# Attention in pairs of heads, with row maxima split into bf16 parts from PSUM and the kept copies on ScalarE

## The edit

Events now go by pairs of heads (HB = 2, NB = 8 blocks) where they went by groups of four: maxima, split, turns, exponentials and values of a pair. The operands are still loaded, and the results kept and divided, by groups of four. A pair's maxima are held in one of two buffers; TensorE multiplies them by the identity into a PSUM slot, and the four VectorE operations of the split read and update them there. The copy "keep" runs on ScalarE. A split is placed among the next pair's maxima, the turns start three events in.

```diff
@@ -903,8 +903,10 @@
     SLOTS, NP, LAG = 3, 8, 3
-    LEAD, AHEAD = 2, 3
-    units, max_units, tokens = HG * NT, HG * tiles, tiles * P
+    SPLIT_AT, LEAD, AHEAD = 1, 3, 3
+    HB = 2
+    NB, per_group = H // HB, HG // HB
+    units, max_units, tokens = HB * NT, HB * tiles, tiles * P
     stack, a1 = area(0, [SLOTS, 2, HG, L], BF16)
     vaug, a2 = area(a1, [NT, H, 2 * DH])
@@ -920,20 +922,20 @@
-    events, later = [("max", 0, i) for i in range(max_units)] + [("split", 0, 0)], []
-    for g in range(NG):
-        if g:
-            later += [("split", g, 0)]
-        turns = [("turn", g, hh) for hh in range(HG)]
-        maxima = [("max", g + 1, i) for i in range(max_units if g + 1 < NG else 0)]
-        for i in range(max(len(maxima), LEAD + HG)):
+    events, later = [("max", 0, i) for i in range(max_units)], []
+    for b in range(NB):
+        turns = [("turn", b, hh) for hh in range(HB)]
+        maxima = [("max", b + 1, i) for i in range(max_units if b + 1 < NB else 0)]
+        for i in range(max(len(maxima), LEAD + HB)):
             later += maxima[i:i + 1]
-            if LEAD <= i < LEAD + HG:
+            if i == SPLIT_AT - 1:
+                later.append(("split", b, 0))
+            if LEAD <= i < LEAD + HB:
                 later.append(turns[i - LEAD])
-    n_first = later.index(("turn", 0, HG - 1)) + 1
+    n_first = later.index(("turn", 0, HB - 1)) + 1
     events += later[:n_first]
     later, n_exp, done, tail = later[n_first:], 0, 0, []
-    starts = [later.index(("turn", g, HG - 1)) + 1 for g in range(1, NG)]
+    starts = [later.index(("turn", b, HB - 1)) + 1 for b in range(1, NB)]
     def due(unit):
@@ -943,25 +945,32 @@
                 return a0 + -(-(a1 - a0) * (unit - u0) // (u1 - u0))
         return len(later)
-    for g in range(NG):
+    def ends_group(k):
+        return k % (NT * per_group) == NT * per_group - 1
+
+    for b in range(NB):
         for i in range(units):
-            events.append(("exp", g, i))
+            events.append(("exp", b, i))
             n_exp += 1
-            events += tail
-            tail = []
-            if n_exp > LAG and (n_exp - LAG) % HG == 0:
-                k = (n_exp - LAG) // HG - 1
+            events += tail[0:1]
+            tail = tail[1:]
+            if n_exp > LAG and (n_exp - LAG) % HB == 0:
+                k = (n_exp - LAG) // HB - 1
                 events.append(("value", k // NT, k % NT))
-            if n_exp > LAG + 1 and (n_exp - LAG - 1) % HG == 0:
-                k = (n_exp - LAG - 1) // HG - 1
+            if n_exp > LAG + 1 and (n_exp - LAG - 1) % HB == 0:
+                k = (n_exp - LAG - 1) // HB - 1
                 events.append(("value_end", k // NT, k % NT))
-                if k % NT == NT - 1:
-                    events.append(("keep", k // NT, 0))
-                    tail = [("den", k // NT, 0)]
+                if ends_group(k):
+                    tail = [("keep", k // NT // per_group, 0), ("den", k // NT // per_group, 0)]
             upto = due(n_exp)
             events += later[done:upto]
             done = upto
-    events += [("value", NG - 1, NT - 1), ("value_end", NG - 1, NT - 1), ("keep", NG - 1, 0), ("den", NG - 1, 0)]
+    finished = {(kind, e[1], e[2]) for e in events for kind in (e[0],) if kind in ("value", "value_end")}
+    for k in range(NB * NT):
+        for kind in ("value", "value_end"):
+            if (kind, k // NT, k % NT) not in finished:
+                events.append((kind, k // NT, k % NT))
+    events += [("keep", NG - 1, 0), ("den", NG - 1, 0)]
@@ -973,17 +982,16 @@
     number, order, nth, seen = {}, [], {}, {}
     for e in events:
-        if e[0] in ("max", "exp", "turn", "den") or e in extras:
+        if e[0] in ("max", "split", "exp", "turn", "den") or e in extras:
             number[e] = len(order)
             order.append(e)
             kind = "extra" if e in extras else e[0]
             nth[e] = seen.get(kind, 0)
             seen[kind] = nth[e] + 1
-    last_use = {g: number[("exp", g, units - 1)] for g in range(NG)}
-
-    mx = small[:, 128:128 + max_units]
-    mrest = small[:, 160:160 + max_units]
-    rden = small[:, 192:192 + max_units].rearrange("p (t g o) -> p t g o", t=tiles, g=HG)
+    last_use = {g: number[("exp", (g + 1) * per_group - 1, units - 1)] for g in range(NG)}
+
+    mx = [small[:, a:a + max_units] for a in (128, 160)]
+    rden = small[:, 192:192 + HG * tiles].rearrange("p (t g o) -> p t g o", t=tiles, g=HG)
     mparts = mparts[:, 0:max_units, :]
     STACK_RUNS = (((0, 0, 2), (2, 0, 1), (3, 0, 1), (4, 1, 2)), ((0, 0, 2), (2, 1, 2), (4, 0, 1), (5, 0, 1)))
@@ -1003,7 +1011,7 @@
              proj_bias_in, near_parts, near_rest, a_exp, ternary_done, padded, picked, pj_in):
         parts_out = (parts_out0, parts_out1, parts_out2, parts_out3)
         stack_in = (stack_in0, stack_in1, stack_in2)
-        read_by = {"max": max_done, "exp": exp_done, "turn": turn_done, "den": den_done,
+        read_by = {"max": max_done, "split": split_done, "exp": exp_done, "turn": turn_done, "den": den_done,
                    **{kind: extra_out for kind in ("sum", "rank_in", "rank")}}
         def slot(e):
@@ -1186,7 +1194,8 @@
             pe.wait_ge(v_out, NT)
             pe.wait_ge(prep["neg_ident_in"], 16)
             for e in events:
-                kind, g, i = e
+                kind, b, i = e
+                g = b // per_group
                 s = g % SLOTS
                 if e in number:
                     acquire(pe, e)
@@ -1208,23 +1217,27 @@
                                          prep["uT"][:, half * 512:half * 512 + 512], start=True, stop=True)
                     last.then_inc(full, 1)
                 elif kind == "max":
-                    hh, qt = i % HG, i // HG
-                    if i == 0:
+                    hh, qt = b % per_group * HB + i % HB, i // HB
+                    if i == 0 and b % per_group == 0:
                         pe.wait_ge(stack_in[s], 16 * loads * (g // SLOTS + 1))
                     matmul_wide(pe, slot(e), stack[0:ROWS, s, 0, hh, qt * P:(qt + 1) * P],
                                 stack[0:ROWS, s, 1, hh, :], True, True).then_inc(full, 1)
+                elif kind == "split":
+                    pe.wait_ge(max_done, max_units * (b + 1))
+                    pe.matmul(slot(e)[:, 0:max_units], ident[:, :], mx[b % 2], start=True, stop=True)\
+                      .then_inc(full, 1)
                 elif kind == "turn":
-                    pe.wait_ge(split_done, g + 1)
+                    pe.wait_ge(split_done, b + 1)
                     for qt in range(tiles):
                         last = pe.matmul(slot(e)[MAX_ROW:FAR_ROW, qt * P:(qt + 1) * P],
                                          mparts[:, i * tiles + qt, :], neg_ident[:, :],
                                          start=True, stop=True)
                     last.then_inc(full, 1)
                 elif kind == "exp":
-                    hh, kt = i % HG, i // HG
+                    hh, kt = b % per_group * HB + i % HB, i // HB
                     if kt == 0:
-                        pe.wait_ge(turn_done, g * HG + hh + 1)
-                        if g == 0 and hh == 0:
+                        pe.wait_ge(turn_done, b * HB + i % HB + 1)
+                        if b == 0 and i == 0:
                             pe.wait_ge(near_parts, 3)
                     lhsT = stack[0:ROWS, s, 1, hh, kt * P:(kt + 1) * P]
                     q0, q1, x0 = near_queries(kt)
@@ -1248,19 +1261,19 @@
                     last.then_inc(full, 1)
                 elif kind in ("value", "value_end"):
                     if kind == "value":
-                        pe.wait_ge(exp_done, g * units + (i + 1) * HG)
-                        if i == 0 and g:
+                        pe.wait_ge(exp_done, b * units + (i + 1) * HB)
+                        if i == 0 and g and b % per_group == 0:
                             pe.wait_ge(kept, g)
                     a, z = (0, 512) if kind == "value" else (512, tokens)
-                    for hh in range(HG if a < z else 0):
-                        n = nth[("exp", g, i * HG + hh)]
+                    for hh in range(b % per_group * HB, (b % per_group + 1) * HB) if a < z else ():
+                        n = nth[("exp", b, i * HB + hh % HB)]
                         last = pe.matmul(pair[3][32 * hh:32 * hh + 32, a:z],
                                          vaug[:, i, g * HG + hh, :], probs[n % NP][:, a:z],
                                          start=i == 0, stop=i == NT - 1)
                     if z == tokens and a < z:
                         last.then_inc(value_done, 1)
                 elif kind == "den":
-                    pe.wait_ge(kept, g + 1)
+                    pe.wait_ge(kept, b + 1)
                     for qt in range(tiles):
                         last = pe.matmul(slot(e)[:, qt * P:(qt + 1) * P], o_sb[:, qt * P:(qt + 1) * P],
```

(61 more changed lines are left out.)

## The program it belongs to

```python
scores = jnp.einsum('bhqd,bhkd->bhqk', q, k) * scale     # B=4, H=16, N=640, D=16
scores = scores + compute_bias(N, N, rel_bias_table)
attn = jax.nn.softmax(scores, axis=-1)                    # exact row maximum is subtracted
out = jnp.einsum('bhqk,bhkd->bhqd', attn, v)
out = jnp.transpose(out, (0, 2, 1, 3)).reshape(B, N, C)
out = out @ w_proj.T + b_proj
```

## Where the time went without the edit

| what | value |
| --- | --- |
| median of 3 runs | 393.97 us (390.54 to 401.42) |
| profiled execution, its own time | 392.16 us |
| its span, slowest core (core 3) | 390.0 us |
| spans of the cores of role 1 (1, 3, 5, 7) | 387.9, 390.0, 389.6, 384.9 us |
| spans of the cores of role 0 (0, 2, 4, 6) | 374.6, 374.7, 376.1, 375.8 us |
| granted TensorE clock of core 3 | 0.823 |
| TensorE, VectorE, ScalarE, GpSimd busy | 274.6, 249.4, 168.2, 191.1 us |
| first and twentieth maximum (VectorE) start at | 53.47 and 68.29 us |
| last maximum starts at | 173.1 us |
| first of 320 recorded value products, last | 87.6, 206.4 us |

### Profiler output for the unedited kernel

How to read it: one execution, slowest core, us unless ns; L and a number is a source line. 1 busy time by engine, 2 the same in 40 slices (tenths; PEclk the granted TensorE clock), 3 DMA queues, 4 the chain that set the end, 5 groups by cost and what they waited for, 6 DMA issues and landing times. The chain is left out here.

```text
span 390.0 us, 4508 instructions; the slowest of 8 cores (374.6 to 390.0 us)
## 1 busy us (share of the span) xinstructions
PE 274.6 (70%) x1489; PEld 153.1 (39%) x1489; DVE 249.4 (64%) x570; ACT 168.2 (43%) x333; POOL 191.1 (49%) x147
## 2 busy tenths in 40 slices
PE   5998569877898758887996899980774261138363
PEld 1787431322333213323434468870432020027262
DVE  0743559789547975883542700999374899999620
ACT  1133561353474327455781331320276876595020
POOL 6630053039999999997003060600021768778220
PEclk9999985599699969996998899996588555558869
DMA  5796698000007352000200000000000000000000
GB/s 174 240 269 185 173 257 223 0 0 3 1 0 138 40 155 89 15 0 18 96 2 0 2 0 0 2 0 1 28 0 0 0 2 0 1 0 0 1 2 19
DMA packets 13855, 20.80 MB, mean 53 GB/s; under 512 B 6025, under 2 KB 10809, under 8 KB 13314
## 3 DMA queue, kind: packets, MB, share of 16 engines
q1 hardware_dynamic: 12850, 19.13, 18.6%
q10 hardware_dynamic: 976, 1.33, 1.2%
HBM read 18.01 MB, written 2.50 MB: 53 GB/s over the span
## 5 line engine op out<-in xcount | busy, mean ns | idle before, releaser
L1294 DVE CUSTOM_DVE_ANT_0 psum<-psum,bias_q 128x640 f32<-128x640 f32 x80 | 64.8, 841 | 23.8 <-PE psum L230 23.5
L1398 ACT ACTIVATE arena<-psum 128x640 f32<-128x640 f32 x60 | 41.0, 703 | 38.2 <-DVE psum L1311 34.3
L1238 PE MATMUL psum<-arena 114*128 114x128 bf16 (+3 forms) x152 | 35.6, 307 | 15.3 <-ACT arena L1398 11.8
L230 PE MATMUL psum<-arena 114*128 114x512 bf16 (+1 forms) x160 | 40.6, 350 | 7.2 <-DVE small L1294 2.7
L1311 DVE TENSOR_TENSOR psum<-psum,bias_q 128x384 f32<-128x384 f32 (+1 forms) x60 | 31.2, 526 | 21.9 <-PE psum L1238 21.8
L1514 POOL TENSOR_TENSOR bias_k<-bias_q,arena 128x512 f32<-128x512 f32 x26 | 32.7, 1278 | 20.7 <-ACT bias_q L1700 16.4
L1821 DVE TENSOR_TENSOR_SCAN late<-psum,bias_k 128x512 f32<-128x512 f32 x32 | 37.3, 1204 | 5.5 <-ACT psum L1694 3.8
L1580 PE MATMUL psum<-arena,picks 96*128 96x128 bf16 (+1 forms) x59 | 15.7, 383 | 35.3 <-ACT bias_q L1700 18.5
L1694 ACT ACTIVATE psum<-arena,a_rep 128x512 f32<-128x512 f32 (+1 forms) x64 | 32.0, 528 | 16.8 <-DVE late L1821 13.2
L212 POOL TENSOR_TENSOR arena<-arena 128x384 f32<-128x384 f32 (+2 forms) x24 | 15.9, 664 | 37.4 <-ACT arena L205 37.0
L1257 PE MATMUL psum<-arena 128*32 128x512 f32 (+1 forms) x240 | 31.7, 484 | 0.9 <-ACT y_ft L1398 0.9
(11 more groups left out here) (189 smaller groups left out, 609.7 us busy)
## 6 DMA issues: line engine op xcount, KB each, us to landing
bias_q<-strip_dram SPq DMA_DIRECT2D x4, 768.0 KB, 8.4
arena<-qk_dram SPq DMA_DIRECT2D x16, 160.0 KB
arena<-in_x SPq DMA_DIRECT2D x4, 512.0 KB, 9.5
arena<-qk_dram SPq DMA_DIRECT2D x16, 80.0 KB
wfc<-in_wfc SPq DMA_DIRECT2D x1, 1024.0 KB, 16.6
wpj<-in_wpj SPq DMA_DIRECT2D x1, 1024.0 KB, 9.4
late<-in_wfc SPq DMA_DIRECT2D x1, 1024.0 KB, 6.4
late<-in_wpj SPq DMA_DIRECT2D x1, 1024.0 KB, 10.7
```

The source lines that it names most:

```text
L230: last = pe.matmul(out[:, a:min(a + 512, n)], lhsT, rhs[:, a:min(a + 512, n)], start=start, stop=stop)
L1238: last = pe.matmul(slot(e)[:, c0:c1], lhsT, stack[0:ROWS, s, 0, hh, c0:c1], start=True, stop=True)
L1294: dve.tensor_tensor_reduce(out=slot(e)[:, 0:L], in0=slot(e)[:, 0:L], in1=bias_q[:, w0:w0 + L], scale=1.0, scalar=LOWEST, op0=ALU.add, op1= ...
L1398: act.activation(probs[n % NP][:, 0:tokens], slot(e)[:, 0:tokens], ACT.Exp).then_inc(exp_done, 1)
```

## Expected

TensorE was taken to bound attention: some 131 us left after a 14 us start, less about 2, at 90 to 95% busy, makes 150 to 157 us instead of 145. With some unevenness, 11 us more: 405 us, range 394 to 417.

## On the chip

Run time went up by 2.4%.

The changed kernel takes 400.65 us (median of 4 runs, 400.29 to 403.8); the kernel before, in all its runs up to then, 396.59. The ratio is 1.0237 with a 95% interval of 1.0122 to 1.0353: slower by about 2.4%, with 1.2 and 3.5% as the ends of the interval. The ratio compares only executions in which neither half of the chip ran at a lowered clock, while the medians are of all executions; so it isn't the quotient of the medians, and stands for some 9 us where they differ by 4.1. In the profiled execution the cores of role 1 span 395.6, 393.8, 395.7 and 398.3 us, those of role 0 384.1 to 389.6.

The account below looks back on a forecast made before the run.

Parts of the forecast that it names:

- The value products: Attention, TensorE: by pairs only two strips run side by side, 1.4 us for each of 40 steps, about 26 us more.
- That TensorE's idle time hides only part: Attention on core 3: time added on TensorE can hide only in its idle 28 us of 145.
- The earlier start: Before the first exponential: ten of twenty maxima, at 0.78 us each, no longer stand ahead, saving about 8 us.
- The splits and the copies: VectorE: splits from PSUM no longer stall behind GpSimd, about 9 us; kept copies leave VectorE, 3 us, partly on the path.
- Unevenness of pairs: Attention: pairs without a TensorE-biased head lean on VectorE, others on TensorE; three slots can't even it out; some time, unsized.
- The sum: Attention stage on core 3: 150 to 157 us instead of 145, plus some unevenness; kernel 11 us more, 405 us.
- The other side, 384 us if idle time hid the values: Attention: values fill TensorE's idle time, so the 20 us removed win and the kernel takes 384 us; chance of faster 0.15.

## Review

### Why the prediction was right, and which of its sizes missed

**The cause.** The kernel got slower because attention by pairs puts only two heads' value products on TensorE at a time, each in its own strip of 32 rows of PSUM, where four ran side by side before, and because pairs cost time of their own; together they outweigh what the other parts of the change gain. The change with groups of four put back took 384.3 us, 0.971 of the kernel before; the change itself 400.65 us, 1.0237. With groups of four, sending the value products to two 32-row strips instead of four, and nothing else, took it from 384.3 to 399.1 us. That one step alone makes nearly the whole distance. With the pairs kept and their value products spread over four strips, the kernel took 395.5 us, so pairs cost time without the lost strips too.

**The value products: right.** The step said that four strips run side by side, that a pair gets half the work done in the same time, and that this adds 26 us of TensorE. In the trace eight matmuls for four heads took 1.06 us and four for two heads 1.05 us; TensorE's time on them went from 31.91 to 57.84 us, 25.9 more. The Trainium skill, "TensorE: Matmul & The Clock Gate", section "Why this matters for your kernels", states the same for products with few output rows: placed in separate 32-partition column groups they run concurrently. The two rows, 1.06 and 1.05 us, agree.

**That TensorE's idle time hides only part: right.** In the kernel before, with nothing changed but two strips for four, 23.7 us more of TensorE made some 10 us more of kernel (405.8 us, ratio 1.0265).

**The earlier start: right, 9.4 us for the 8 forecast.** The first exponential of core 3 came at 67.7 us instead of 77.1; on cores 1 and 5 the gain is 9.1 and 9.5 us, on core 7, whose first maximum came 2.8 us later, 6.1.

**The splits and the copies: right together, not told apart.** The step put the stalls of the splits at 9 us and the kept copies moved from VectorE at up to 3. In the kernel before the three later splits took 3.4, 5.2 and 3.2 us; from PSUM, 0.8 us each. With groups of four, those parts of the change alone (identity product, second buffer of maxima, copies on ScalarE, and the new places of split and turns) made the kernel 0.971 of what it was, 11.5 us. What each of them is worth, and how much of it came with the clock, wasn't tried. The operations that stalled longest on core 3 were four casts (0.91 to 2.22 us) and a subtraction (2.27 us) that read SBUF while GpSimd worked on SBUF; the same operations reading PSUM took 0.17 to 0.20 us under the same GpSimd load. The Trainium skill, "SBUF — State Buffer", section "SBUF: two separate sides", says that VectorE and GpSimd share one pair of SBUF ports, and that a VectorE operation in a two-port mode, or with two SBUF inputs against a GpSimd operation that reads SBUF, and the GpSimd operation lock each other out of it for a whole instruction. The delays of up to 2.1 us, beside GpSimd operations of 2.3 to 2.8 us, agree.

**Unevenness of pairs: pairs do cost time of their own, but that unevenness is the reason isn't shown.** The prediction said that a pair without a head whose bias TensorE adds leans on VectorE and the other kind on TensorE, and gave this "some" time and no number. With four strips for a pair the kernel took 395.5 us (0.9996), where groups of four took 384.3 (0.971): 11 us. With two strips it is 1.5 us (399.1 to 400.65). So the two losses don't add; that TensorE, kept busy by two strips, leaves pairs little room to lose more is a reading of this, not a test. What the 11 us consist of is not settled. In the trace of pairs with four strips, the ten exponentials of a pair that contains a head with its bias on TensorE took 20.8 us, those of the pair without one 14.4, with TensorE 78% busy in both; the two pairs before them took 20.5 and 15.0. That fits unevenness, but the slower ones also carry a group's start, and the one of 20.8 us had 11 maxima beside it against 9. The seventh pair, again with such a head and a group's start but only 3 maxima beside it, took 14.2 us; so such a head alone doesn't make a pair slow. The wait for the kept copy, 4.4 us of standing TensorE, was tried: issued two exponentials later, the first value products wait no more, and the kernel took 400.35 instead of 400.65 us (392.2 instead of 395.5 with four strips, ratios within each other's intervals), so it can be 3.3 of the 11 us at most. Doubling the number of chains of maximum, split and turn (eight for four) wasn't tried alone.

**The sum: its difference right, in part by luck.** The prediction let attention's stage (core 3, 52 to 197 us) grow from 145 us to 150 to 157 and the kernel by 11 us, to 405. The last operation of attention came 9.9, 6.0, 5.9 and 13.6 us later on the four cores of role 1, and the kernel took 400.65 us, 4.1 us more by the medians and some 9 by the ratio of 1.0237. So the direction and the growth held, and the time was about 4 us over. Inside the sum terms missed that nearly cancel. The stage was cut off at 197 us, where attention on core 3 went on to 209.3: TensorE was busy 126.75 us over the whole, not 117.28. It put the added work at some 27 us; the value products added 25.9 us and the identity products 3.2, and yet TensorE was busy only 14.8 us more (141.57). Everything else on TensorE thus took some 14 us less, where the sum took back 2. After the first 14 us that left 130.94 us of TensorE, close to the sum's 129, by luck. And TensorE was busy 88% of that stretch, not 90 to 95:

```profile
66.00:215.29 149.29, 130.94 (x838) 48.43 (x835) 90.03 (x228) 75.36 (x113) 96.08 (x45) 0.99 0.15 39
```

The 14 us fit a better clock: the 160 matmuls of the maxima, the same before and after, took 40.6 us of TensorE and then 36.0. From 76 to 190 us of core 3, first before, then after:

```profile
76.00:190.00 114.00, 91.37 (x637) 34.94 (x635) 80.06 (x175) 57.55 (x89) 95.94 (x44) 0.90 0.19 47
```

```profile
76.00:190.00 114.00, 100.98 (x650) 36.88 (x648) 73.62 (x187) 54.55 (x83) 94.83 (x45) 1.00 0.18 47
```

Before, TensorE stood 5.45 us behind a stalled split and then ran at the lower level of its clock, 0.50, from 141 to 144 us, where eight value matmuls took 1.94 us instead of 1.06:

```profile
141.00:144.00 3.00, 3.00 (x13) 0.58 (x12) 1.16 (x3) 0.70 (x1) 2.83 (x3) 0.50 0.93 279
```

```profile
141.48 1.94 PE L1257 MATMUL psum<-arena 128*32 128x512 f32 x8
```

After, those pauses are gone: from 76 to 205 us TensorE doesn't wait longer than 1.48 us at once. How many of the 14 us are the clock's is not measured by a run; that a low clock costs that order of time is: with groups of four, the same ten exponentials took 27.4 us on a core with a clock of 0.68 there and 20.3 us on one with 1.00.

**The other side, 384 us if idle time hid the values.** It hid only part of them. After the change TensorE is busy 32.96 of 37 us in the stretch of mixed maxima and exponentials, and 15.81 of the last 16 us, so at the end next to no idle time was left for them.

### What to carry to other kernels

Count what runs side by side on TensorE before cutting a group smaller: four outputs of 32 rows cost what two cost (1.06 and 1.05 us here), so half a group costs as much as a whole one. Judge the parts of a change one by one: here the small operations read from PSUM, the kept copies and the new order of split and turns together were worth 3% with the groups left alone, and the pairs took back more than that. Two losses in the same stage need not add (here 4.5% and 2.9% apart, 5.3% together), so undoing one of them can show only part of its price; set the other one right first, or measure all four corners.

### What the runs showed of the hardware that was not expected

- The busier kernel got the better clock. From 76 to 190 us of core 3 TensorE was busy 91.4 us at a granted clock of 0.90 before, and 101.0 us at 1.00 after; with pairs on four strips it was 91.8 to 93.2 us, by core of role 1, at 0.88 to 0.90. So taking work off TensorE came with a lower clock; that the one brings the other wasn't tried alone.
- The clock isn't the same on cores that run the same program side by side: in the kernel by groups of four it was 0.93 from 76 to 190 us on two cores of role 1 and 0.99 on the other two.
- The four operations of a split, on 20 columns, took 0.18 to 2.27 us from SBUF in the kernel before, the long ones all while GpSimd was working, and from PSUM, on 10 or 20 columns, 0.17 to 0.20 us with GpSimd working or not.
